# Moving the transposes of the next x in the feed-forward stage behind the 512-column matmuls

**Trace summary.** The page is one execution under the profiler, slowest core; times in us unless marked ns, Lnnn a source line. Parts: engine busy times, 40 slices in busy tenths (PEclk is TensorE's granted clock), DMA queues, the critical chain, the costliest instruction groups (busy, mean ns, idle before and its releaser), DMA issues. The chain is left out here.

```text
span 1013.1 us, 26324 instructions
## 1 busy us (share of the span) xinstructions
PE 961.2 (95%) x8445; PEld 850.5 (84%) x8445; DVE 781.6 (77%) x3038; ACT 617.9 (61%) x1915; POOL 418.1 (41%) x788
## 2 busy tenths in 40 slices
PE   5899999998999899989998999899999996999996
PEld 3588989897989898979898989798889985888895
DVE  5776787877797779777977797779687877787885
ACT  4265666756575667565766675657666667555553
POOL 3432353434353435343534353434343533244434
PEclk9999999999999999999999999999999998999998
DMA  9000000000000000000000000000000011000101
GB/s 329 25 2 4 4 3 2 3 2 5 2 3 2 5 2 4 1 5 1 4 2 5 2 3 2 5 2 3 3 4 2 2 57 39 11 31 21 41 21 42
DMA packets 15380, 17.71 MB, mean 17 GB/s; under 512 B 2892, under 2 KB 14181, under 8 KB 15256
## 3 DMA queue, kind: packets, MB, share of 16 engines
q1 hardware_dynamic: 14552, 13.88, 4.2%
q10 hardware_dynamic: 704, 2.17, 0.6%
HBM read 11.74 MB, written 4.19 MB: 16 GB/s over the span
## 5 line engine op out<-in xcount | busy, mean ns | idle before, releaser
L1224 POOL TENSOR_SCALAR s<-s,neg_em,inv 128x256 f32<-128x256 f32 x512 | 277.0, 556 | 0.1
L867 ACT ACTIVATE s<-s,neg_m 128x256 f32<-128x256 f32 x512 | 253.0, 502 | 0.0
L1221 POOL TENSOR_TENSOR r<-em,inv 128x12 f32<-128x12 f32 x128 | 26.7, 209 | 427.7 <-DVE inv L1055 427.7
L1038 DVE CUSTOM_DVE_ANT_0 s<-ps_s,masks 128x256 f32<-128x256 f32 x512 | 186.7, 421 | 0.1
L858 ACT ACTIVATE q_hi<-ps_proj,bias_col 128x256 fp32r<-128x256 f32 x129 | 61.2, 474 | 184.8 <-PE ps_proj L575 184.8
L670 PE MATMUL ps_row<-pt,v 128*64 128x128 f32 (+1 forms) x1536 | 139.4, 317 | 1.0 <-DVE ot_lo L1117 1.0
L1114 DVE COPY pt<-ps_row 128x512 f32<-128x512 f32 x128 | 87.6, 684 | 64.4 <-PE ps_row L615 63.7
L670 PEld LDWEIGHTS ps_row<-pt,v 128*64 128x64 f32 x1536 | 90.1, 136 | 36.6 <-issue 1.1
L615 PE MATMUL ps_pt<-ident,s 128*128 128x128 f32 x512 | 85.9, 292 | 17.1 <-issue 16.8
L867 ACT ACTIVATION_READ_ACCUMULATOR s<-s,neg_m 128x1 f32 x512 | 99.5, 194 | 0.0
L997 DVE SCALAR_TENSOR_TENSOR q_lo<-ps_proj,bias_col,q_hi 128x256 fp32r<-128x256 f32 x129 | 61.4, 476 | 47.5 <-ACT key_hi L858 47.4
(11 more groups left out here) (264 smaller groups left out, 2611.4 us busy)
## 6 DMA issues: line engine op xcount, KB each, us to landing
x_res<-in_x SPq DMA_DIRECT2D x8, 512.0 KB, 10.4
out<-f_y SPq DMA_DIRECT2D x16, 256.0 KB, 2.1
raw_k<-in_wk ACTq DMA_DIRECT2D x1, 1024.0 KB, 7.9
raw_v<-in_wv SPq DMA_DIRECT2D x1, 1024.0 KB, 9.8
raw_q<-in_wq ACTq DMA_DIRECT2D x1, 1024.0 KB, 11.4
raw_o<-in_wo SPq DMA_DIRECT2D x1, 1024.0 KB, 10.6
f_int_gate<-in_w_gate SPq DMA_DIRECT2D x1, 768.0 KB, 4.9
f_int_up<-in_w_up SPq DMA_DIRECT2D x1, 768.0 KB, 6.7
```

The costliest lines, as they stand in the source:

```text
L867: last = nc.scalar.activation(s[:, slot, u, :], s[:, slot, u, :], ACT.Exp, bias=neg_m[:, slot, u:u + 1], accum_out=total[:, slot, u:u + 1])
L1038: nc.vector.tensor_tensor_reduce(out=s[:, slot, u, :], in0=ps_s[h][:, tile * WIN:(tile + 1) * WIN], in1=masks[:, MASK_AT[2 * st.cp + tile] ...
L1224: last = nc.gpsimd.tensor_scalar(s[:, slot, u, :], s[:, slot, u, :], neg_em[:, slot, u:u + 1], inv[:, slot, u:u + 1], ALU.add, ALU.mult)
```

**Starting point.**

| what | value |
| --- | --- |
| median of 3 runs | 1016.48 us |
| profiled execution, its own time | 1014.9 us |
| its span | 1013.1 us |
| TensorE (PE) busy | 961.2 us, 95% of the span |
| VectorE (DVE) busy | 781.6 us, 77% |
| ScalarE (ACT) busy | 617.9 us, 61% |
| GpSimd (POOL) busy | 418.1 us, 41% |
| first and last transpose of the stretch changed | 873.5 and 997.0 us |
| transposes of the stretch changed (L1469) | 64 in all, median 272 ns of one from start to end |
| granted TensorE clock, mean | 0.979 |

**Task.**

```python
x = x + _layernorm(attn(_layernorm(x)))          # 16 heads, window of 129
# the feed-forward stage, w_* are int32, SCALE = 1/127
wg, wu, wd = (w.astype(x.dtype) * SCALE for w in (w_gate, w_up, w_down))
n = _layernorm(x)
gate = einsum('bsd,hd->bsh', n, wg)              # d = 256, h = 768
up = einsum('bsd,hd->bsh', n, wu)
h = silu(gate) * up
x = x + _layernorm(einsum('bsh,dh->bsd', h, wd))
```

**Change tried.** The eight transposes of the next chunk leave their place between up and down. They now stand inside block `m = 4` (`TRANSPOSE_AT`), one behind each of its four gate and four up matmuls. The wait for the normalised x moves to the start of that block, and the wait for the two PSUM banks is left out, since the wait at the start of the chunk already covers it. The increment of `gate_mm` and `up_mm` stays on the last matmul, ahead of the transpose behind it.

```diff
+TRANSPOSE_AT = KH - 2
...
-            def transpose_x(c):
-                pe.wait_ge(xn_done, c + 1)
-                for k in range(KE):
-                    if reached(c, 1):
-                        pe.wait_ge(xnt_lo, KE * c)
-                    for tile in range(TB):
-                        last = nc.tensor.transpose(ps_t[k][:, tile * P:(tile + 1) * P], xn[:, tile, k * P:(k + 1) * P],
-                                                   ident[:, :])
+            def transpose_x(at):
+                k, tile = at // TB, at % TB
+                last = nc.tensor.transpose(ps_t[k][:, tile * P:(tile + 1) * P], xn[:, tile, k * P:(k + 1) * P], ident[:, :])
+                if tile == TB - 1:
                     last.then_inc(xt_mm, 1)
...
                 for m in range(KH):
+                    if m == TRANSPOSE_AT:
+                        pe.wait_ge(xn_done, c + 2)
...
-                        last.then_inc(gate_mm if n == "gate" else up_mm, 1)
-                transpose_x(c + 1)
+                                if i == len(parts) - 1 and k == KE - 1:
+                                    last.then_inc(gate_mm if n == "gate" else up_mm, 1)
+                                if m == TRANSPOSE_AT and KE * i + k < TB:
+                                    transpose_x((n == "up") * TB + KE * i + k)
```

**Effect.** Slower: a run takes 0.62% more time than it did.

The change makes the kernel slower. The medians are 1023.01 us after (1022.1 to 1024.55, 8 runs) and 1016.03 us before (1014.79 to 1019.73, 8 runs). The ratio is 1.0062, with a 95% interval of 1.0049 to 1.0076, so about 6.3 us (5.0 to 7.7); the two medians alone differ by 7.0.

What follows compares the result with a forecast made beforehand. The prediction took TensorE to set the pace. Per chunk, 0.87 us of row removed, 0.87 of scattered transposes and 0.6 of wait added: 8 x 0.6 = 4.8 us, 1016.48 to 1021.2 us, range 1017.8 to 1023.8.

Steps and rivals of the forecast that it cites:

- TensorE sets the pace: In down, the chain of waits runs through TensorE's 48 matmuls at 0.12 us each, following the transposes without a wait.
- A scattered transpose costs about what one in the row costs: Between long matmuls in gate and up: 0.105 us per transpose, against 0.11 in the row between up and down.
- Down then waits 0.6 us a chunk for block 4 of `hidt_lo`: In down after eight matmuls: TensorE wants block 4 at 944.59 us, VectorE's first ends near 945.17; about 0.6 us wait.
- Block 5 is ready when asked for: In down, block 5 is asked for twelve matmuls after block 4 and is ready, so no wait there.
- The sum: Over eight chunks: 8 x (0.87 - 0.87 + 0.6) = 4.8 us added, so 1016.48 becomes 1021.2 us.
- The range: Whole kernel: 1017.8 to 1023.8 us, from scattered transposes at 0.06 us (1.6 us added) to 0.14 (some 6.8).
- The way to the other side: Scattered transposes at 0.065 us, no wait in down: 2.8 us saved, 1013.7 us; faster by over 0.2% given 0.06.

**Why the prediction was right, and where its sum was short.**

The main cause of the slowdown (a median of 1023.01 us against 1016.03) is a wait that the row of transposes had hidden. In each chunk TensorE computes gate and up for six blocks of hidden units, 0 to 5, and then down, which needs from VectorE the low half of each block's product, `hidt_lo`. In the kernel before, TensorE spent 0.87 us a chunk on transposes between the last up matmul and down, and VectorE needed that time: after the last up it first multiplies block 5 (0.69 us) and only then writes the `hidt_lo` of block 4 (0.61 us). Without the row TensorE reaches block 4 of down too early, and that costs 0.70 us a chunk. With the row only moved ahead of block 4 of gate and up, and nothing scattered, the kernel took 1022.02 us, ratio 1.0059, with that wait in all eight chunks; with the transposes scattered as in the change but down in an order that asks for block 4 after 16 matmuls instead of 8, the wait was gone and it took 1017.88 us, ratio 1.0015.

- *TensorE sets the pace.* This held. Before, the chain of waits through the loop lay on TensorE alone, and with the transposes left where they were and down reordered nothing changed (1016.08 us, ratio 0.9995).
- *A scattered transpose costs about what one in the row costs, 0.105 us against 0.11.* This held nearly. It measured 0.12 us: 0.35 us from one scattered transpose to the next, less 0.228 for the long matmul between. With the wait removed, a chunk with eight scattered ones is 0.118 us longer than with the row; of that, some 0.03 is a small wait at block 5, where one matmul starts 0.15 us before the next instead of 0.12. Hiding a transpose's own weights behind 512 columns brought nothing: the weights of the matmul behind it start to load only when the transpose starts (both at 927.73 us), and that matmul is 0.48 us long instead of about 0.40. That this load sets the cost is read from these starts; no run took the load away. That 0.105 came so near is in part luck, since it was half the cost of two transposes that stand side by side in attention and load 66 columns of weights, not 128.
- By the Trainium skill, page "TensorE: Matmul & The Clock Gate", section "LDWEIGHTS (loading the stationary operand)", a weight load takes its columns divided by 1.2, in nanoseconds, which makes an estimate of about 107 ns for 128 columns. The 0.87 us for eight transposes in a row, 109 ns each, are near it and the 0.12 us for a scattered one is 14% above it, but the trace's own records of these loads are longer, 0.14 us for a transpose's and 0.19 us for a 512-column matmul's. So the pace of the row fits the figure, and no run here shows that the load is what sets it.
- *Down then waits 0.6 us a chunk for block 4 of `hidt_lo`.* The wait was there, at that matmul, in all eight chunks, and the time until the matmul could start was 0.59 us. But its cost was 0.70. The prediction left out the restart: the matmul's weights are held back by the same wait (both start at 933.65 us), it takes 0.39 us instead of 0.28, and the next starts 0.23 us behind it instead of 0.12.
- *Block 5 is ready when asked for.* It was: with the wait at block 4 in place no second one shows. Once the later order had taken the wait at block 4 away from the scattered kernel, block 5 did hold down up, by the 0.03 us above.
- *The sum, 4.8 us in eight chunks and 1021.2 us.* The way and the mechanism were right, the size was short: the period of a chunk grew by 0.778 us, 6.2 us in eight. The two mis-sized terms are the wait (0.66 to 0.71 us by the runs instead of 0.6) and the transposes (about 0.1 us a chunk more than the row instead of 0).
- *The range, 1017.8 to 1023.8 us.* The terms given for it, transposes at 0.06 and at 0.14 us, add 1.7 us (the prediction has 1.6) and 6.8 us to 1016.48, which is 1018.2 and 1023.3; the stated ends lie 0.4 and 0.5 us further out, with no term for that. The measured median lies inside either.
- *The way to the other side, cheap transposes at 0.065 us and no wait.* Neither half came about. Even without the wait at block 4 the scattered order did not beat the row: 1017.88 us against 1016.4.

**What to carry to other kernels.**

Before moving work away from a place where its engine looks busy for nothing, ask who uses that time. Here 0.87 us of transposes were the cover for two VectorE instructions, and the chain of waits of the kernel before does not show such cover, because nothing waited. Take the time at which the next consumer will then ask, and set it against the time at which the producer, in its own order of work, will have finished. Here scattering was no gain by itself either: behind a 512-column matmul a 128-column transpose loaded its own weights unseen, but those of its neighbour no longer did, and it cost 0.12 us against 0.11 in the row. VectorE's own order, the multiply of block 5 ahead of the `hidt_lo` of block 4, is part of the wait; whether another order there would spare it was not tried.

**What the runs showed that was not expected.**

Here a wait on TensorE cost more than the profile's list of waits shows. The kernel after the change waits in down once a chunk for `hidt_lo`, which VectorE writes. The list gives 0.43 us a chunk, 3.5 us in all, and by the runs with and without it the wait is worth 0.66 to 0.71 us a chunk, some 5.5 us in all. The list counts from the modelled end of the matmul before, though the next could have started 0.12 us after its start and not 0.28, and the restart adds 0.11 us, read as the weight load that stood behind the wait: 0.43 + 0.16 + 0.11 = 0.70.
